# Another order of VectorE's work in attention, a later reload of one token chunk, and the first Q slice outside the input stage

### What is the reference?

```
xn = layernorm(x)
q, k, v = xn @ Wq.T, xn @ Wk.T, xn @ Wv.T       # 32 query heads, 8 key/value heads of 128
q, k = rotate(q), rotate(k)                      # rotary embedding
p = softmax(causal(q @ k.T / sqrt(128)))         # four query heads share a key/value head
s = (p @ v) @ Wo.T
router = 8 * softmax(xn @ Wr.T + br)             # 8 experts of rank 16
g = silu(2 * sum over experts (router * (xn @ A.T)) @ B.T)
out = x + s * g
```

### What does the change do?

VectorE, in each step: the first block's maximum is taken ahead of the division of the contexts, and the rotation of a finished Q or K chunk stands between the first and the second maximum; before, the order was contexts, both maxima, sums, rotation. The last of the four token chunks of the contexts (and its part of heads 28 to 30) is loaded back after the last step; the first eight output products are reordered so that the two that read this chunk come last. The first Q slice is no longer multiplied in the input stage from a buffer of its own; it goes through the ring, after the A slice. The input has nine quarter buffers, not seven, and K takes two matmuls for each quarter that comes in, where K and Q together took four.

```diff
-XS = 7
+XS = 9
-FIRST = 3
-SLICES = [("K", 0), ("V", 0), ("A", 0)] + [s for g in GROUP_SLICES for s in g]
+FIRST = 4
+SLICES = [("K", 0), ("V", 0), ("A", 0), ("Q", 0)] + [s for g in GROUP_SLICES for s in g]
-BEFORE = 28
+BEFORE = 36
-FIRST8 = [2, 3, 4, 5, 6, 7, 0, 1]
+FIRST8 = [0, 1, 2, 4, 5, 6, 3, 7]
+BANK8 = [2, 3, 4, 5, 6, 7, 0, 1]
...
-        RELOADS[_s + 1 + _i].append((_tc, _i))
-RELOADS[NSTEP - 5].append((4, 0))
+        _s = max(i for i in range(NSTEP) if 4 * NSL - 4 + _tc in ENDS[i]) + 1 + _i if _tc < 3 else NSTEP
+        RELOADS[_s].append((_tc, _i))
+RELOADS[NSTEP - 4].append((4, 0))
+RELOADS[NSTEP].append((5, 0))
...
# run_vector, the steps
             for s in range(NSTEP + LAG + 2):
+                if s < NSTEP:
+                    row_maximum(s, 0)
                 if pv_of(s - 1) is not None:
...
                     e.tensor_tensor(cst[k % 2][:], o[:, 0:256], rbs[:], ALU.mult).then_inc(S["v_ctx"], 1)
-                if s < NSTEP:
-                    hg, r = divmod(s, 16)
-                    for b in range(units(s)):
-                        u, n = unit(s, b), unit_cols(s, b)
-                        o = u % 3 * 1024
-                        e.wait_ge(S["t_S"], u + 1)
-                        e.reduce_max(st[:, NM + u % 12:NM + u % 12 + 1], psS[:, o:o + n], axis=AX.X,
-                                     negate=True).then_inc(S["v_mx"], 1)
-                    if units(s) == 2:
...
+                if 1 <= s <= NSTEP:
+                    for ci in ENDS[s - 1]:
+                        if chunk_name(ci)[0] != "V":
+                            rope(chunk_name(ci))
+                if s < NSTEP and units(s) == 2:
+                    u = unit(s, 1)
+                    row_maximum(s, 1)
...
-                if 1 <= s <= NSTEP:
-                    for ci in ENDS[s - 1]:
-                        if chunk_name(ci)[0] != "V":
-                            rope(chunk_name(ci))
...
# run_tensor, the input stage
-                        m = 4 * (4 * (tb % 4) + q)
+                        m = 2 * (4 * (tb % 4) + q)
...
-                        for i in range(m, m + 4):
-                            if i < 32:
-                                first_k(tc, i)
-                            else:
-                                first_q(tc, i - 32)
+                        for i in range(m, m + 2):
+                            first_k(tc, i)
...
-            for c in range(NEC):
-                first_q(3, c)
...
+            for ci in range(12, 16):
+                ring_chunk(ci, 0, 32)
...
# run_tensor, the output stage
-            for c in range(4):
+            for c in range(28):
                 for n in FIRST8[:6]:
                     w_product(n, c)
-            e.wait_ge(S["v_ctx"], NSTEP // 2)
-            b_product(0)
-            b_product(1)
-            for c in range(4):
-                for n in (0, 1):
-                    w_product(n, c)
-            for c in range(4, 28):
-                for n in FIRST8:
+                if c == 3:
+                    e.wait_ge(S["v_ctx"], NSTEP // 2)
+                    b_product(FIRST8[6])
+                    b_product(FIRST8[7])
+            for c in range(28):
+                for n in FIRST8[6:]:
                     w_product(n, c)
```

More of the change, by code:

```diff
@@ L146 @@
 for _tc in range(4):
-    EVENTS += [("K", _tc), ("Q", _tc)]
+    EVENTS += [("K", _tc)]
 EVENTS += [chunk_name(_ci) for _ci in range(4, 4 * NSL) if chunk_name(_ci)[0] != "A"]
@@ L164, in w_bank @@
 def w_bank(n):
-    return n if n < 8 else WBANK[(n - 8) % 6]
+    return BANK8[POS[n]] if n < 8 else WBANK[(n - 8) % 6]
 def b_bank(n):
-    return n if n < 8 else 6 + n % 2
+    return BANK8[POS[n]] if n < 8 else 6 + n % 2
 def gt_slot(n):
@@ L180 @@
     for _i in range(4):
-        _s = max(i for i in range(NSTEP) if 4 * NSL - 4 + _tc in ENDS[i])
-        RELOADS[_s + 1 + _i].append((_tc, _i))
-RELOADS[NSTEP - 5].append((4, 0))
+        _s = max(i for i in range(NSTEP) if 4 * NSL - 4 + _tc in ENDS[i]) + 1 + _i if _tc < 3 else NSTEP
+        RELOADS[_s].append((_tc, _i))
+RELOADS[NSTEP - 4].append((4, 0))
+RELOADS[NSTEP].append((5, 0))
 class Sems:
     NAMES = (
-        "d_con d_x0 d_x1 d_x2 d_x3 d_x4 d_x5 d_x6 d_s0 d_s1 d_s2 d_s3 d_s4 d_s5 d_s6 d_s7 d_s8 d_s9 d_s10 d_s11 "
-        "d_q0a d_q0b d_cs0 d_cs1 d_cs2 d_cs3 d_bc0 d_bc1 d_o00 d_o01 d_o02 d_o03 d_o10 d_o11 d_o12 d_o13 "
+        "d_con d_x0 d_x1 d_x2 d_x3 d_x4 d_x5 d_x6 d_x7 d_x8 d_s0 d_s1 d_s2 d_s3 d_s4 d_s5 d_s6 d_s7 d_s8 d_s9 d_s10 d_s11 "
+        "d_cs0 d_cs1 d_cs2 d_cs3 d_bc0 d_bc1 d_o00 d_o01 d_o02 d_o03 d_o10 d_o11 d_o12 d_o13 "
         "d_o20 d_o21 d_o22 d_o23 d_lows d_vt0 d_vt1 "
         "d_tr0 d_tr1 d_tr2 d_tr3 d_tr4 d_tr5 d_tr6 d_ctx0 d_ctx1 d_low d_xT0 d_xT1 d_xT2 d_xT3 "
-        "d_in0 d_in1 d_in2 d_in3 d_in4 d_in5 "
+        "d_in0 d_in1 d_in2 d_in3 d_in4 d_in5 d_in6 "
         "d_o0 d_o1 d_o2 d_o3 d_o4 d_o5 d_o6 d_o7 "
@@ L197 @@
         "t_R s_lg t_r1 v_rmx s_rex v_rrc v_rsc t_r2 v_sc8 t_ex s_scE v_lows "
-        "t_proj t_q0 s_evac v_rot v_rope t_S v_mx v_nb s_exp v_sum v_rcp v_rhi v_rlo g_diag t_pv v_rb v_ctx "
+        "t_proj s_evac v_rot v_rope t_S v_mx v_nb s_exp v_sum v_rcp v_rhi v_rlo g_diag t_pv v_rb v_ctx "
         "t_B s_silu t_W v_gate g_add"
@@ L250, in build_nc @@
         with ExitStack() as c1:
-            q0w = c1.enter_context(sb("q0w", [128, E], BF16))
+            xb = [c1.enter_context(sb("xb%d" % i, [128, 1024], BF16)) for i in range(3)]
             wr_b = c1.enter_context(sb("wr_b", [128, NEC * 8], BF16))
@@ L255, in build_nc @@
             br_s = c1.enter_context(sb("br_s", [8, 1], F32))
-            xb = [c1.enter_context(sb("xb%d" % i, [128, 1024], BF16)) for i in range(3)]
             with ExitStack() as c1x:
@@ L286, in build_nc @@
             kacc = p1.enter_context(ps("kacc", [128, 512], F32))
-            qacc = p1.enter_context(ps("qacc", [128, 512], F32))
+            _free = p1.enter_context(ps("free", [128, 512], F32))
             racc = p1.enter_context(ps("racc", [128, 512], F32))
@@ L448, in rope @@
                 e.wait_ge(S["s_evac"], EVI[name] + 1)
-                if EVI[name] < 8:
+                if EVI[name] < 4:
                     e.wait_ge(S["d_cs%d" % tc], 32)
@@ L479, in run_vector @@
                                        ALU.mult, ALU.mult).then_inc(S["v_nmr"], 1)
-                if i == 3 and tc >= 0:
-                    rope(("K", tc))
                 if i == 1 and tc >= 1:
-                    rope(("Q", tc - 1))
-            rope(("Q", 2))
+                    rope(("K", tc - 1))
+            rope(("K", 2))
             rope(("K", 3))
-            rope(("Q", 3))
             e.wait_ge(S["s_aff"], 2 * TBL)
@@ L508, in run_vector, with row_maximum @@
                                 ALU.mult).then_inc(S["v_lows"], 1)
+            for tc in range(4):
+                rope(("Q", tc))
+            def row_maximum(s, b):
+                u, n = unit(s, b), unit_cols(s, b)
+                o = u % 3 * 1024
+                e.wait_ge(S["t_S"], u + 1)
+                e.reduce_max(st[:, NM + u % 12:NM + u % 12 + 1], psS[:, o:o + n], axis=AX.X,
+                             negate=True).then_inc(S["v_mx"], 1)
             for s in range(NSTEP + LAG + 2):
+                if s < NSTEP:
+                    row_maximum(s, 0)
                 if pv_of(s - 1) is not None:
@@ L522, in run_vector @@
                     e.tensor_tensor(cst[k % 2][:], o[:, 0:256], rbs[:], ALU.mult).then_inc(S["v_ctx"], 1)
-                if s < NSTEP:
-                    hg, r = divmod(s, 16)
-                    for b in range(units(s)):
-                        u, n = unit(s, b), unit_cols(s, b)
-                        o = u % 3 * 1024
-                        e.wait_ge(S["t_S"], u + 1)
-                        e.reduce_max(st[:, NM + u % 12:NM + u % 12 + 1], psS[:, o:o + n], axis=AX.X,
-                                     negate=True).then_inc(S["v_mx"], 1)
-                    if units(s) == 2:
[L532 to L535, removed]
+                if 1 <= s <= NSTEP:
[5 more added lines that the diff above has]
+                    row_maximum(s, 1)
+                    e.wait_ge(S["v_mx"], u + 1)
+                    e.tensor_tensor(st[:, NB + s % 12:NB + s % 12 + 1],
+                                    st[:, NM + (u - 1) % 12:NM + (u - 1) % 12 + 1],
+                                    st[:, NM + u % 12:NM + u % 12 + 1], ALU.min).then_inc(S["v_nb"], 1)
                 if s >= 1 and (s - 1) % 2 == 1 and s - 1 < NSTEP:
@@ L599, in evac_k0 @@
                 evac(("K", tc), kacc)
-            def evac_q0(tc):
-                e.wait_ge(S["t_q0"], tc + 1)
-                evac(("Q", tc), qacc)
             def evac_ring(ci):
@@ L619, in run_scalar @@
                     xevac(4 * tb - 1)
+                if i == 0 and tc >= 1:
+                    evac_k0(tc - 1)
                 norm(4 * tb + 3)
@@ L623, in run_scalar @@
                 xevac(4 * tb + 2)
```

(39 more changed lines are left out.)

### What does the profiler show before the change?

How to read it: one execution, slowest core, us unless ns; L and a number is a source line. 1 busy time by engine, 2 the same in 40 slices (tenths; PEclk the granted TensorE clock), 3 DMA queues, 4 the chain that set the end, 5 groups by cost and what they waited for, 6 DMA issues and landing times.

```text
span 3312.9 us, 53953 instructions; the slowest of 8 cores (3283.7 to 3312.9 us)
## 1 busy us (share of the span) xinstructions
PE 2979.4 (90%) x15477; PEld 1509.9 (46%) x15780; DVE 1540.1 (46%) x3414; ACT 998.7 (30%) x2011; POOL 914.7 (28%) x1712
## 2 busy tenths in 40 slices
PE   2799999998998999999999899987599999999999
PEld 2444544444444544444445444443244444444444
DVE  4723756656666656666665665675300000000000
ACT  4722433433344334334333343343300000000000
POOL 2312323323333323233333232322122222222222
PEclk7899999999999999999999999998699999999999
DMA  8814666676676567667666567669844444444442
GB/s 205 230 38 74 105 98 96 105 109 103 98 110 111 92 93 111 103 103 108 103 106 106 90 103 111 101 107 219 185 105 114 107 113 114 107 115 111 109 115 74
DMA packets 773612, 373.01 MB, mean 113 GB/s; under 512 B 617032, under 2 KB 714704, under 8 KB 773328
## 3 DMA queue, kind: packets, MB, share of 16 engines
q1 hardware_dynamic: 627440, 215.34, 35.7%
q0 software_dynamic: 75456, 87.07, 18.1%
q10 hardware_dynamic: 70432, 67.13, 6.4%
HBM read 258.74 MB, written 50.86 MB: 93 GB/s over the span
## 4 chain that ended last, share of the span: by engine, by line
PE 68%; DVE 12%; issue 8%; DMA 6%; ACT 2%; SPq 1%; ACTq 1%; DVEq 1%; POOL 0%; POOLq 0%
PE pb L806 27%; PE pw L1004 26%; DVE st L529 6%; PE pb L946 5%; PE psS L915 5%; DMA pt<-pr 3%; DMA xs<-x_tok 2%; ACT pr L666 1%; DVE rbs L520 1%; DVE rsw L454 1%; PE pb L941 1%; SPq L389 1%; DVE st L433 1%; DVE qr L461 1%; PE racc L878 1%
## 5 line engine op out<-in xcount | busy, mean ns | idle before, releaser
L806 PE MATMUL pb<-big,wreg 128*128 128x512 bf16 x5828 | 1426.6, 382 | 14.8 <-DVE cst L522 5.1
L666 ACT ACTIVATE pr<-psS,st 128x1024 bf16<-128x1024 f32 (+7 forms) x768 | 658.3, 861 | 808.3 <-DVE st L533 493.1
L529 DVE TENSOR_REDUCE st<-psS 128x1 f32<-128x1024 f32 (+7 forms) x768 | 684.2, 910 | 400.8 <-PE psS L918 286.4
L806 PEld LDWEIGHTS pb<-big,wreg 128*128 128x128 bf16 x6016 | 565.6, 98 | 601.3 <-issue 21.8
L1004 PE MATMUL pw<-big,wreg 128*128 128x512 bf16 x2758 | 619.2, 380 | 4.0 <-ACT gt L716 1.2
L766 POOL TENSOR_SCALAR dhi<-id_b,st 128x128 bf16<-128x128 bf16 x512 | 219.5, 429 | 1135.9 <-DVE st L557 1113.0
L568 DVE TENSOR_TENSOR gt<-gt,pw 128x512 f32<-128x512 f32 x128 | 88.1, 688 | 829.9 <-PE pw L1004 817.0
L915 PE MATMUL psS<-k,qr 128*128 128x512 bf16 (+3 forms) x1262 | 362.7, 353 | 82.0 <-ACT pr L666 79.3
L1004 PEld LDWEIGHTS pw<-big,wreg 128*128 128x128 bf16 x2816 | 275.3, 98 | 333.8 <-issue 2.0
L797 POOL TENSOR_TENSOR gt<-gt,xt 128x512 f32<-128x512 f32 x128 | 160.8, 1256 | 691.2 <-DVE gt L568 683.6
L716 ACT ACTIVATE gt<-pw 128x512 f32<-128x512 f32 x128 | 75.8, 598 | 836.8 <-PE pw L966 766.0
(11 more groups left out here) (78 smaller groups left out, 1601.5 us busy)
## 6 DMA issues: line engine op xcount, KB each, us to landing
xs<-x_tok SPq DMA_DIRECT2D x64, 512.0 KB, 7.7
xt<-xT SPq DMA_DIRECT2D x128, 256.0 KB, 3.8
outT<-gt ACTq DMA_DIRECT2D x128, 256.0 KB, 4.2
wreg<-wq POOLq DMA_DIRECT2D x248, 128.0 KB, 4.5
wreg<-wo POOLq DMA_DIRECT2D x88, 256.0 KB, 5.4
ctxs<-cst ACTq DMA_DIRECT2D x256, 64.0 KB, 1.6
big<-ctxs ACTq DMA_DIRECT2D x16, 896.0 KB, 11.9
pt<-pr SPq DMA_TRANSPOSE x768, 3.3
```

The source lines that it names most:

```text
L529: e.reduce_max(st[:, NM + u % 12:NM + u % 12 + 1], psS[:, o:o + n], axis=AX.X, negate=True).then_inc(S["v_mx"], 1)
L666: e.activation(pr[u % NPR][:, 0:n], psS[:, u % 3 * 1024:u % 3 * 1024 + n], AF.Exp, bias=bias, scale=1.0, accum_out=st[:, SM + u % 16:SM + ...
L806: ins = e.matmul(bank[:], ring_w(sl, c), xnt(c, tc), start=(c == 0), stop=(c == NEC - 1))
```

### How long did it take before?

| what | value |
|---|---|
| time, median of 3 runs | 3302.25 us (3300.35 to 3304.08) |
| the profiled execution, its own time | 3314.45 us |
| its span on the slowest core | 3312.9 us |
| spans of the 8 cores | 3283.7 to 3312.9 us |
| TensorE busy | 2979.4 us, 90% of the span |
| VectorE, ScalarE, GpSimd busy | 46%, 30%, 28% |
| mean granted TensorE clock of that core | 0.964 |
| chain that ended last | PE 68%, DVE 12%, issue 8%, DMA 6%, ACT 2% |

### Did it help?

Slower: a run takes 3.0% more time than it did.

The kernel became slower: the ratio to the kernel before is 1.0301 (95% interval 1.0279 to 1.0323), about 99 us, with single executions at 3398.9, 3402.8 and 3407.6 us against 3303 us.

What follows compares the result with a forecast made beforehand. Three limits: token transfers in the input stage, TensorE's wait for score banks in attention, DMA engines shared by reloads and transposes at attention's end. Sum: 3302 + 5 - 12 - 10, about 3285 us, range 3258 to 3308.

Steps and rivals of the forecast that it cites:

- the price of that delay: Attention: contexts get divided a maximum (0.9 us) later, which can add to TensorE's 23.1 us wait for them; not in the sum.
- the 12 us: Attention: a fifth of TensorE's 61.5 us wait for score banks the exponential has not freed, taken back by VectorE's new order.
- The input stage: Start of the kernel, bound by token transfers: gives back 10 to 18 us, but with the moved matmuls costs about 5 us.
- The cost of the moved matmuls: Behind the input stage: 96 matmuls that used TensorE's idle time now stand where it is full, about 20 us.
- its 10 us: End of attention: a quarter of the context reloads moves behind the last transpose, taking back 10 of about 25 us excess.

### Why was the prediction wrong?

It forecast 3285 us, faster by 17; the kernel became 3.0% slower, about 99 us.

**The main cause is the first maximum ahead of the division of the contexts** (VectorE's step that scales them and reads them out of PSUM). Contexts and product chunks take turns in two PSUM banks, and a new chunk of products may only start when the division has read the contexts out of its bank. With the maximum first, VectorE waits for the scores, takes the maximum (up to 1.23 us) and then divides (0.83 us), while TensorE stands at the chunk's first matmul: 113.9 us in 136 waits between 280 and 2400 us, against 5.1 us in 4 waits before; with 21.2 us in 35 more, which are most likely the same wait, TensorE waits at every one of the 171 chunk starts in whose step a division is due. That move alone made the kernel before 5.4% slower (ratio 1.0537, 1.0497 to 1.0576). With the contexts put back ahead of the maximum in only the 180 of 512 steps in which a chunk starts, and all else of the change kept, the kernel took 3261 us and not 3403.

**The step that failed** is the price of that delay. The prediction saw that contexts get divided one maximum (0.9 us) later, named only the next contexts as waiting for it (23.1 us before), and put nothing for it in the sum. The waiter that mattered was the next product chunk, which showed almost no wait before (2.7 us between 300 and 2200 us) just because the division came first. The diff does not touch the waiting line, so the wait had to be found by asking who needs the bank, not by reading the waits of the old order. The gain set against it did not come from this move either: the 12 us were to come from the scores' wait on the exponential, which between the first score and the last filler product (the product pieces that fill attention) was 67.6 us before and 68.4 us with the first maximum moved alone (means of the 8 cores).

**The rotation between the two maxima** was forecast to help, within the 12 us given to attention, and it was worth more: with that alone the kernel was faster by 1.3% (ratio 0.9868, 0.9839 to 0.9896), about 43 us. Of the scores' wait on the exponential it took 5 us (67.6 to 62.4). It no longer stands ahead of the next step's division, on which the contexts waited 24.0 us before and 2.1 us then. TensorE's mean granted clock between the first score and the last filler product rose from 0.97 to 0.99; the levels are 1.2 and 2.4 GHz, so fewer matmuls ran at the lower one. In the kernel before, the window from 810 to 820 us has a clock of 0.83 with a wait of 3.36 us in it; that shorter waits are what raised the clock is argued from such windows and was not isolated. The Trainium skill (TensorE: Matmul & The Clock Gate, What's actually happening) says that the clock is lowered for an idle array and that activity releases it; the trace agrees in that window, but the sum of idle time does not tell the clock: the changed kernel had 0.99 with 250 us of idle time in that stretch, and the kernel before 0.97 to 0.98 with 166 us (means of the six cores whose traces hold every matmul).

**The input stage** did better than forecast. It was to give back 10 to 18 us against 20 us of matmuls moved behind it; its last K chunk ran 27 us earlier (from about 158.5 us, before 185.4), with transfers at 243 to 298 GB/s between 20 and 140 us where they had run at 163 to 245. How much of that the two more buffers gave, and how much the weights and matmuls that left the stage, was not isolated. Attention began 7.5 us earlier on the slowest core (6.2 us as the mean of the 8), where the forecast had 5 us later. The cost of the moved matmuls, about 20 us, was right.

**The late reload** did not give its 10 us. It was said to move behind the last transpose, but it stands only behind the last exponential: it was issued from 2449.7 us on, the last transpose began at 2451.6 us and took 15.0 us, where the last one before took 3.07 us. On all cores of every kernel run with the late reload that transpose took 13.4 to 15.0 us, and 3.1 to 4.2 us in every kernel run without it. Nothing was saved on the whole: the transposes on the chain of waits from 2200 us on sum to 50 us in the changed kernel and 51 us before (means of the 8 cores). With the late reload but the old order on VectorE, the stretch from the last filler product to the output was 80.5 us, before 83.1 (means of the 8 cores); with the rotation moved it was 91.2 us with the late reload (and the first maximum first in the steps without a chunk start) and 81.7 us without. The single cores of each kernel lie about 20 us apart, and the late reload was not run alone, so only this much is known: it gave at most a few us.

### What carries over to other kernels?

Before an engine's work is reordered, list for each result all that waits for it, buffers that it frees included: a wait of nearly zero may be zero because of the order that is about to go. Work whose input is already there belongs ahead of work that has to wait for its input; here the division fitted into the idle time before the scores came, and the maximum could not have started then. And a transfer placed behind the last instruction that feeds a stage isn't behind the transfers that this instruction starts.

### What did the runs show of the hardware?

We had not expected that GpSimd's scaling of the diagonals and VectorE's rotation are slower beside each other. With the rotation at the end of the step, it runs just when GpSimd scales the diagonals; with the rotation between the maxima it does not. Single instructions of the kernel before show it: GpSimd's four scalings from 1003.57 us on, with a rotation beside them, take 0.47 to 0.55 us each, and the four from 1017.35 us on, with none beside them, 0.37 us. The rotation's first product, begun before them at 1003.37 us, took 0.42 us, its second one, of the same size and beside them, 0.50 us. The groups of the kernel before with the first maximum moved alone (rotation at the end), us busy and mean ns:

```profile
L771 POOL TENSOR_SCALAR dlo<-id_b,st 128x128 bf16<-128x128 bf16 x512 | 229.7, 449 | 0.0
...
L454 DVE TENSOR_TENSOR rsw<-raw,wreg 64x512 bf16<-64x512 bf16 x160 | 75.9, 475 | 2.1
```

and of the changed kernel (rotation between the maxima):

```profile
L767 POOL TENSOR_SCALAR dlo<-id_b,st 128x128 bf16<-128x128 bf16 x512 | 188.4, 368 | 0.0
...
L456 DVE TENSOR_TENSOR rsw<-raw,wreg 64x512 bf16<-64x512 bf16 x160 | 67.0, 419 | 2.1
```

As a mean over all steps the same instruction takes 449 or 368 ns on GpSimd and 475 or 419 ns on VectorE; all three kernels with the old place of the rotation have 448 to 449 ns on GpSimd, all three with the new one 368 to 372. The Trainium skill (SBUF — State Buffer, Who interferes with whom) says that a VectorE instruction with two inputs in SBUF contends with a GpSimd instruction that reads SBUF; the trace agrees in direction, with these means, but not for every instruction: the last addition of the rotation, which also has two inputs in SBUF, took 0.43 us at 1004.92 us with GpSimd at work beside it, and 0.42 us in the changed kernel without.
